# Attention with additive masks as 64-row products, and the diagonal fills of two heads side by side

**Profiler page.** One profiled execution on the slowest core, in us unless ns is written; L12 is line 12 of the kernel. 1 busy time (PEld: TensorE's weight loads), 2 busy tenths in 40 slices (PEclk: granted clock), 3 DMA queues, 4 the chain that ended last, 5 costly groups with the idle time before them and its releaser, 6 DMA issues. The chain is left out here.

```text
span 1345.1 us, 32608 instructions
## 1 busy us (share of the span) xinstructions
PE 1226.9 (91%) x13048; PEld 709.8 (53%) x13080; DVE 860.2 (64%) x1737; ACT 572.0 (43%) x857; POOL 253.0 (19%) x433
## 2 busy tenths in 40 slices
PE   6889999999999999889989977996899999979998
PEld 3523333333333333265656644443788888867775
DVE  7487888887888888057222263898566766664432
ACT  3416767777767777732223204563112111112221
POOL 4400010001000100020466500224311222300000
PEclk9959999999999999999999997998899999999999
DMA  4501211111222110060242230000200000000000
GB/s 128 77 2 17 41 29 27 28 27 27 38 39 32 27 29 4 8 218 0 69 143 87 77 123 0 1 1 0 81 4 4 3 4 4 3 3 0 16 16 32
DMA packets 33836, 49.47 MB, mean 37 GB/s; under 512 B 11995, under 2 KB 22331, under 8 KB 32955
## 3 DMA queue, kind: packets, MB, share of 16 engines
q1 hardware_dynamic: 29211, 36.55, 12.1%
q0 software_dynamic: 3744, 10.23, 2.4%
q10 hardware_dynamic: 768, 1.05, 0.2%
HBM read 23.63 MB, written 9.31 MB: 24 GB/s over the span
## 5 line engine op out<-in xcount | busy, mean ns | idle before, releaser
L671 DVE TENSOR_REDUCE at_block_max<-at_p_ring 128x4 f32<-128x512 f32 x576 | 367.8, 686 | 75.1 <-PE at_p_ring L577 42.6
L648 ACT ACTIVATE at_probs<-at_p_score,abias 128x1024 f32<-128x1024 f32 (+2 forms) x320 | 318.9, 1029 | 125.1 <-PE at_p_score L607 70.6
L577 PE MATMUL at_p_ring<-kt,qt 64*128 64x128 bf16 (+3 forms) x1152 | 187.2, 284 | 15.0 <-DVE at_block_max L671 6.9
L622 PE MATMUL at_p_out<-at_probs,at_vs 128*32 128x512 f32 (+3 forms) x1536 | 165.5, 503 | 0.4 <-ACT at_probs L648 0.4
L601 PE MATMUL at_p_score<-qt,kt 64*128 64x512 bf16 (+3 forms) x768 | 146.5, 332 | 5.7 <-ACT at_probs L648 4.8
L577 PEld LDWEIGHTS at_p_ring<-kt,qt 64*128 64x128 bf16 x1152 | 69.9, 95 | 126.9 <-DVE at_block_max L671 86.6
L714 POOL TENSOR_TENSOR at_shift<-shift,at_row_max 128x16 f32<-128x16 f32 x32 | 7.1, 222 | 422.8 <-DVE at_row_max L677 422.8
L601 PEld LDWEIGHTS at_p_score<-qt,kt 64*128 64x128 bf16 x768 | 38.4, 94 | 86.7 <-ACT at_probs L648 54.4
L2098 ACT COPY rc_ta<-rc_bank 128x256 f32<-128x256 f32 x32 | 10.4, 375 | 149.8 <-PE rc_bank L1852 149.8
L2240 PE MATMUL fi_p_in<-fi_xt,w_in 128*128 128x512 f32 x128 | 62.4, 611 | 0.7 <-ACT fi_xt L2276 0.7
L607 PE MATMUL at_p_score<-anticausal,ident 128*128 128x128 bf16 (+1 forms) x384 | 62.9, 246 | 0.0
(11 more groups left out here) (346 smaller groups left out, 2155.8 us busy)
## 6 DMA issues: line engine op xcount, KB each, us to landing
qt<-qparts SPq DMA_DIRECT2D x96, 64.0 KB, 2.5
kt<-kparts SPq DMA_DIRECT2D x96, 64.0 KB, 2.5
rows<-moe_chosen SPq DMA_DIRECT2D x4, 1024.0 KB, 4.8
w_routed<-in_w_routed_dram SPq DMA_DIRECT2D x1, 2816.0 KB
x<-in_x_dram SPq DMA_DIRECT2D x4, 512.0 KB, 8.9
moe_table<-rows SPq DMA_DIRECT2D x4, 512.0 KB, 2.7
out_dram<-x SPq DMA_DIRECT2D x4, 512.0 KB, 2.9
w_down<-in_w_down_dram SPq DMA_DIRECT2D x1, 1408.0 KB
```

The source lines that it names most:

```text
L577: mm = pe.matmul(bank[:, col:col + nb * P], qt[nxt][h * ROWS:(h + 1) * ROWS, pair, t * P:(t + 1) * P], kt[nxt][h * ROWS:(h + 1) * ROWS, pa ...
L622: mm = pe.matmul(p_out[32 * h:32 * h + 32, left(k):QC], vs[(now - e[2]) % BUFS][:, key, h, :], probs[g % PROBS][:, h % 2, at:at + w], star ...
L648: act.activation(probs[g % PROBS][:, :, 0:len(pairs) * w], p_score[g % 2][:, :, 0:len(pairs) * w], ACT.Exp, bias=abias[:, c * TPB + key:c ...
L671: dve.tensor_reduce(dst, src, AX.X, ALU.max).then_inc(s["fill_used"], 1)
```

**Old kernel.**

- median of 3 runs: 1333.31 us (1327.91 to 1334.1)
- profiled execution: span 1345.1 us; no time of its own beside the span is given
- busy in the span: TensorE 1226.9 us, TensorE weight load 709.8, VectorE 860.2, ScalarE 572.0, GpSimd 253.0
- costliest group: L671, the maxima of the banks: 576 instructions, 367.8 us on VectorE
- mean granted TensorE clock: 0.959

**Reference program.**

```python
def _L0_attn_ref(hidden_states, W_attn, b_attn, W_proj, b_proj):   # H = 32 heads, D = 8
    ...
    scores = jnp.einsum('bhqd,bhkd->bhqk', q, k) / jnp.sqrt(jnp.float32(D))
    causal = cols <= rows
    scores = jnp.where(causal, scores, jnp.float32(MASKED_BIAS))
    alibi = jnp.where(causal, (cols - rows).astype(scores.dtype), 0.0)
    scores = scores + alibi * m
    probs = jax.nn.softmax(scores, axis=-1)
    attn = jnp.einsum('bhqk,bhkd->bhqd', probs, v)
```

**Modification.**

1. A mask is no longer the identity (128 rows) times a 128-wide mask. It is a sum over 64 rows, for the left and the right 64 columns of each block ("side" 0 and 1): `mask_rows` is the stationary operand (64 rows, 128 outputs), `query_mask` (fills) or `key_mask` (scores) the moving one. For a fill it is two products of 4x64 columns per head, for a score group two products of 64 (narrow) or 2x64 (wide) columns per head. Both heads' halves of the rows hold the same numbers, so head 0's products run on rows 0 to 63 and head 1's on rows 64 to 127.
2. The masks of a score group are issued side by side: side 0 of head 0, side 0 of head 1, side 1 of head 0, side 1 of head 1.
3. The diagonal fills of a pair's two heads are one event for PE: it waits for both ring banks, then issues the eight fill products alternating between heads (and so banks and row halves), then the four mask products alternating. `slot_events` never parts them.
4. The constants come as one table `masks` of 128x768 fp32 in place of two of 128x128, and ACT prepares the bf16 copies with five casts in place of three.

```diff
@@ -397,6 +397,7 @@
 SLOTS = ROW_SLOTS * TPB
 PAIR_FILLS = 2 * len(FILLS)
 ROTATED = 0
+DIAGONALS = [n for n, fill in enumerate(FILLS) if fill[1] == "diagonal"]
 LOAD_GROUP = 2
 FILLS_PER_GROUP = [2, 5, 1, 1, 3, 0, 3, 0, 4, 1, 2, 1, 2, 2, 2, 1, 2, 2, 2, 0]
 assert sum(FILLS_PER_GROUP) == 2 * PAIR_FILLS
@@ -408,15 +409,19 @@
     order = [(ahead, n // PAIR_FILLS, n % PAIR_FILLS)
              for part, ahead, lo, hi in (("f", 1, 0, ROTATED), ("m", 1, ROTATED, 2 * PAIR_FILLS), ("n", 2, 0, ROTATED))
              for n in range(lo, hi) if part in kind]
-    ev, fill = [], 0
+    ev, fill, due = [], 0, 0
 
     def fills(count):
-        nonlocal fill
-        for one in order[fill:fill + count]:
-            ev.append(("fill",) + one)
-            if one[2] == PAIR_FILLS - 1:
-                ev.append(("max", one[1]))
-        fill += count
+        nonlocal fill, due
+        due += count
+        while fill < min(due, len(order)) or 0 < fill < len(order) and twin(fill):
+            ev.append(("fill",) + order[fill])
+            if order[fill][2] == PAIR_FILLS - 1:
+                ev.append(("max", order[fill][1]))
+            fill += 1
+
+    def twin(n):
+        return order[n][2] // 2 in DIAGONALS and order[n][2] % 2 == 1
...
@@ -566,21 +571,36 @@
                 if in_ring(e):
                     wait_bank(pe, ev, n, u, third)
                     bank = p_ring[ring_bank(e, third)]
-                if e[0] == "fill":
+                twin = e[0] == "fill" and e[3] // 2 in DIAGONALS
+                if twin and e[3] % 2 == 0:
+                    ahead, pair, f = e[1:]
+                    at, nxt = f // 2, (third + ahead) % BUFS
+                    if (pair, f) == (0, 0):
+                        pe.wait_ge(stack_loaded[nxt], turn(ahead) * (STACK_DMAS * 16) + STACK_DMAS * 16)
+                    wait_bank(pe, ev, n + 1, u, third)
+                    banks = bank, p_ring[ring_bank(ev[n + 1], third)]
+                    for i, (t, b0, _) in enumerate(FILLS[at][0]):
+                        for h in range(2):
+                            rows = slice(h * ROWS, (h + 1) * ROWS)
+                            pe.matmul(banks[h][:, i * P:(i + 1) * P], qt[nxt][rows, pair, t * P:(t + 1) * P],
+                                      kt[nxt][rows, pair, b0 * P:(b0 + 1) * P], start=i == 0, stop=False, skip_group_check=True)
+                    for side in range(2):
+                        for h in range(2):
+                            rows = slice(h * ROWS, (h + 1) * ROWS)
+                            mm = pe.matmul(banks[h][:, :].rearrange("p (b s c) -> p s b c", s=2, c=ROWS)[:, side, :, :],
+                                           mask_rows[rows, 0, side, :], query_mask[rows, side, :, :],
+                                           start=False, stop=True, skip_group_check=True)
+                            if side:
+                                mm.then_inc(s["fill_ready"], 1)
+                elif e[0] == "fill" and not twin:
                     ahead, pair, f = e[1:]
                     at, h, nxt = f // 2, f % 2, (third + ahead) % BUFS
-                    if (pair, f) == (0, 0):
-                        pe.wait_ge(stack_loaded[nxt], turn(ahead) * (STACK_DMAS * 16) + STACK_DMAS * 16)
                     col = 0
-                    blocks, where, _ = FILLS[at]
-                    for t, b0, nb in blocks:
+                    for t, b0, nb in FILLS[at][0]:
                         mm = pe.matmul(bank[:, col:col + nb * P], qt[nxt][h * ROWS:(h + 1) * ROWS, pair, t * P:(t + 1) * P],
                                        kt[nxt][h * ROWS:(h + 1) * ROWS, pair, b0 * P:(b0 + nb) * P],
-                                       start=col == 0, stop=where != "diagonal", skip_group_check=True)
+                                       start=col == 0, stop=True, skip_group_check=True)
                         col += nb * P
-                    if where == "diagonal":
-                        mm = pe.matmul(bank[:, :], ident16[:, :], causal16[:, :, :].rearrange("p b c -> p (b c)"),
-                                       start=False, stop=True, skip_group_check=True)
                     mm.then_inc(s["fill_ready"], 1)
                 elif e[0] == "shift":
                     pe.wait_ge(s["shift_ready"], (u + 1) * 2 if e[2] else (u + 1) * 2 + e[1] + 1)
@@ -602,10 +622,12 @@
                                            kt[now][h * ROWS:(h + 1) * ROWS, pair, key * P:(key + 1) * P],
                                            qt[now][h * ROWS:(h + 1) * ROWS, pair, (c + 1) * QC - w:(c + 1) * QC],
                                            start=i == 0, stop=not diag, skip_group_check=True)
-                    for h in range(2 if diag else 0):
-                        over = score[:, h, 0:len(pairs) * w].rearrange("p (i w) -> p i w", w=w)[:, :, 0:P]
-                        mm = pe.matmul(over, ident16[:, :], anticausal16[:, 0:len(pairs), :],
-                                       start=False, stop=True, skip_group_check=True)
+                    for side in range(2 if diag else 0):
+                        for h in range(2):
+                            rows = slice(h * ROWS, (h + 1) * ROWS)
+                            over = score[:, h, 0:len(pairs) * w].rearrange("p (i w) -> p i w", w=w)
+                            mm = pe.matmul(over[:, :, side * ROWS:(side + 1) * ROWS], mask_rows[rows, 1, side, :],
+                                           key_mask[rows, side, 0:len(pairs), :], start=False, stop=True, skip_group_check=True)
                     mm.then_inc(s["scores_ready"], 1)
                 elif e[0] == "pv":
                     k, unit = e[1], u - e[2]
@@ -735,8 +757,11 @@
             @block.scalar
             def _(act):
                 act.copy(ident16[:, :], ident[:, :])
-                act.copy(causal16[:, :, :], causal[:, :].unsqueeze(1).to_broadcast([P, QC // P, P]))
-                act.copy(anticausal16[:, :, :], anticausal[:, :].unsqueeze(1).to_broadcast([P, 2, P]))
+                act.copy(mask_rows[:, :, :, :], masks[:, :, 0:2 * P].rearrange("p k (s m) -> p k s m", s=2))
+                for side in range(2):
+                    cut = slice(2 * P + side * ROWS, 2 * P + (side + 1) * ROWS)
+                    act.copy(query_mask[:, side, :, :], masks[:, 0, cut].unsqueeze(1).to_broadcast([P, QC // P, ROWS]))
...
@@ -735,8 +757,11 @@
             @block.scalar
             def _(act):
                 act.copy(ident16[:, :], ident[:, :])
-                act.copy(causal16[:, :, :], causal[:, :].unsqueeze(1).to_broadcast([P, QC // P, P]))
-                act.copy(anticausal16[:, :, :], anticausal[:, :].unsqueeze(1).to_broadcast([P, 2, P]))
+                act.copy(mask_rows[:, :, :, :], masks[:, :, 0:2 * P].rearrange("p k (s m) -> p k s m", s=2))
+                for side in range(2):
+                    cut = slice(2 * P + side * ROWS, 2 * P + (side + 1) * ROWS)
+                    act.copy(query_mask[:, side, :, :], masks[:, 0, cut].unsqueeze(1).to_broadcast([P, QC // P, ROWS]))
+                    act.copy(key_mask[:, side, :, :], masks[:, 1, cut].unsqueeze(1).to_broadcast([P, 2, ROWS]))
 
             @block.vector
...
-                causal, anticausal = sba("causal", [P, P]), sba("anticausal", [P, P])
-                causal16, anticausal16 = sba("causal16", [P, QC // P, P], BF16), sba("anticausal16", [P, 2, P], BF16)
+                masks, mask_rows = sba("masks", [P, 2, 3 * P]), sba("mask_rows", [P, 2, 2, P], BF16)
+                query_mask, key_mask = sba("query_mask", [P, 2, QC // P, ROWS], BF16), sba("key_mask", [P, 2, 2, ROWS], BF16)
...
+    k, m, near = p[:, None] % ROWS, col, col[:, 0:ROWS]
+    below, above, own, last = m == k, m - ROWS == k, near > k, ROWS - 1
+    masks = np.concatenate([
+        below, above & (k < last) | (m < ROWS) & (k == last), NEG * own, NEG * (own | (k == last)),
+        below & (k > 0) | (m >= ROWS) & (k == 0), above, NEG * ((near < k) | (k == 0)), NEG * (near < k)], 1)
```

More of the change, by code:

```diff
@@ L490, in ring_place, with attention_phase @@
     return ring_count(by_scalar, u) + (1 + sum(in_ring(e) and (e[0] == "shift") == by_scalar for e in ev[:n]))
-def attention_phase(nc, ident, causal, anticausal, ident16, causal16, anticausal16, abias, shift0, qparts, kparts, v, qrows16, qt, kt,
+def attention_phase(nc, ident, masks, ident16, mask_rows, query_mask, key_mask, abias, shift0, qparts, kparts, v, qrows16, qt, kt,
                     stack_loaded, attn):
@@ L2436, in two_blocks_program @@
                     later = [
-                        (causal[:, :], d["causal"]), (anticausal[:, :], d["anticausal"]),
+                        (masks[:, :, :], d["masks"].rearrange("p (k c) -> p k c", k=2)),
                         (abias[:, :], d["abias"]), (shift0[:, :], d["shift0"]),
@@ L2445, in two_blocks_program @@
                                 chunks, weights, start_loaded, later)
```

(4 more changed lines are left out.)

**Forecast.** PE was taken to set the slot, with DVE next, 5.1 us below. Slots 35, first slot's half clock 1, fills alone 0.4 and last unit 1 sum to 37 us: median 1296, 8 in 10 within 1283 to 1319.

**Effect.** The kernel now needs 1.3% less time.

The changed kernel takes 1312.84 us in the median of four runs (1311.41 to 1315.53), the kernel before 1332.19 (1327.91 to 1334.10, four runs): a ratio of 0.987 [0.984, 0.989]. It is faster by 19.4 us, where 37 were forecast.

What follows compares the result with a forecast made beforehand.

Steps and rivals of the forecast that it cites:

- start, slot -1: Fills alone, bound by DVE at low clock: 0.8 us gained, 0.4 lost to preparation casts, net 0.4.
- last unit: Last unit, without fills: masks shorten, but ACT holds much of the path; bounds 0 and 3 us, 1 taken.
- steps 1 to 3: Per slot diagonal fill pairs save 3.24 us, narrow score masks 1.6, wide ones 1.2; PE's work falls by 6.0.
- first two rivals: Short products cost 0.056 us each whatever their half (1314, chance 0.10); the masks do not overlap (1310, chance 0.06).
- wait for DVE before the last twin: Between paired diagonal fills before score group 9, PE waits about a microsecond for DVE to free banks.
- walk: One slot followed event by event, with bank waits: 2.35 us gained, a slot of 27.3, DVE busy 90%.
- pv 11 0.5 us earlier: At the slot's start DVE begins its run of ten at +2.26 instead of +2.80 us, gain 0.54.
- step 4: All 15 attention slots gain 2.35 us each, 35 in all, plus 1 for the first, partly at half clock.
- fourth rival: PE idles 10% of the slot, mostly between 227.3 and 230, and the clock falls: 1352 us, slower; chance 0.06.
- third rival: PE, waiting for two banks, reaches paired diagonal fills only once DVE is empty: gain 16 us, 1317; chance 0.09.
- DVE alone: In the slots only DVE bounds: 5.1 us gained in each of 15, 77 in all, 1257 us; chance 0.04.
- Paced by number: Short products cost 0.056 us each whatever their half, so the gain falls by 18 to 19 us: 1314; chance 0.10.

Runs made afterwards that it cites:

- second profile of before: The kernel before, unchanged, profiled once more: 1329.4 us timed in one run, profiled span 1327.6 us.
- Short shift: The changed kernel with its loop written out and POOL's shift in one operation instead of five: 1293.8 us, ratio 0.972.
- busy shift: The changed kernel with four 128-row products of 512 columns added before PE waits for the shift of pair 1: 1310.1 us, ratio 0.984.
- scores only with the short shift: The kernel before with only the score masks as 64-row products, loop written out and POOL's shift in one operation: 1298.9 us, ratio 0.977.

**Why the prediction was right and wrong.**

The gain in the attention, step by step: the shift's transpose in slot 0 marks the start, that of each slot its end.

| step | forecast | measured |
|---|---|---|
| start, slot -1 | 0.4 | 1.0 (transpose at 94.77, after 93.77) |
| slot 0, partly at half clock | 3.35 | 3.3 (32.75 to 29.47) |
| 14 more slots | 33 | 15.8 (413.97 to 398.21) |
| last unit | 1 | 0.8 (28.2 to 27.4; 26.7 in the second profile of before) |

The last unit's 0.8 says little: the clock falls in it in the first profile of before and in the changed kernel, and not in the second profile of before.

**Right: the prices (steps 1 to 3).** The halves overlap in writing masks as in scores, the first two rivals are out: a twin 0.44 as forecast, a wide group 0.12 for 0.11, a narrow one 0.06 where 0.11 was taken. PE's busy time fell from 28.9 to 25.0 a slot, DVE's hardly, from 24.5 to 24.1. The Trainium skill's 81 ns for a 128-column product (TensorE: Matmul & The Clock Gate, Back-to-back issue gap) does not hold here: eight such products take 0.22 us, 28 ns each. The wait for DVE before the last twin is 0.80, forecast about a microsecond.

**Nearly right: the walk.** It gave 27.3 and an undisturbed slot takes 27.52, a gain of 2.1 for 2.35. It followed PE, DVE and ACT and left out POOL. Its first line, "pv 11 0.5 us earlier", has the fault in it: the transpose stands there, PE came to it earlier, and a chain with 0.66 us of cover became a wait of 1.10. From score group 0 to pv 11 it is 2.91 us (148.77 to 151.68) for 3.09, 0.18 instead of 0.54. Short shift shows its price, 27.81 to 27.18 when written out. Over 14 slots the 0.25 is 3.5 us.

**Wrong: step 4, "15 slots x 2.35 = 35".** It took every slot to be the undisturbed one. Of the 17 us missing, 3.5 are the walk's and 0.7 come from the last slots of before, which were shorter than 29.62 already; the other 12.9 are slots longer than 27.52, 10.8 of it in the six slots around the three turns, and 1.7 in two slots with waits of 0.78 and 0.90 for the DMA of the shift's rows. The change lets the loop grow from 1755 to 1947 PE instructions, and each turn then waits 2.2 to 2.4 us and runs 3.4 to 6.8 us at the 1.2 GHz level. Nothing in the trace of before shows this wait; the number of instructions, 32608 in the earlier trace rows, and the loop in the code were there, and the forecast counted products only by their time.

**The rivals.** The clock did fall, but the fourth rival had the wrong mechanism: falls follow the turns' waits. The Trainium skill (TensorE: Matmul & The Clock Gate, A second HAM failure mode: psum-queue depth-cycling), weighed there, describes swings from brief idling between groups of products; here PE idles 9% of the undisturbed slots and the clock is 1.00 in them. With the loop written out one slot has a fall, behind a wait of 1.17 for a late DMA. The third rival, a starved DVE, is out in the changed kernel: DVE waits 3.0 us a slot for products, less than the 4.2 of before. DVE alone does not bound it either, with 3.4 us of idle time in 27.5. Paced by number would have given 1314, near the measured time, for a reason that the starts exclude: a right total is no evidence.

**Open.** What holds the slot at 27.18 with 24.17 of DVE and 25.17 of PE in it (the walk's bank waits are argued, not shown); why written-out slots of the changed kernels are longer than looped ones (27.81 to 27.52, 27.18 to 27.02), when those of the kernel before are not (29.54 to 29.62); why PE at times has to wait 0.3 to 1.7 us for the DMA of rows; why a turn waits 1.8 us in one kernel and 3.5 in another. A loop of two slots or fewer instructions by other means was not tried.

**What to carry to other kernels.**

Count the instructions of a hardware loop's body per engine before adding short ones, and compare the packets of the instruction queue in the traces of both loops: cheap products can make each turn dear. When a bottleneck engine gets faster, list every chain that it waits for with its slack, the engines that are busy a tenth of the time too, and shorten those with less slack than the gain. Splitting a change shows where its worth lies: here the score masks have nearly all of it.

**What the runs showed of the hardware.**

- A loop turn of 1755 PE instructions costs no wait; in the six kernels with 1803 to 1971, PE waits 1.8 to 3.5 us at each turn, and in the changed kernel a turn reads 127 KB of instructions.
- The granted clock fell behind 17 of these 18 waits at turns (not behind the 2.86 at 207.44 in busy shift). Behind waits of 1.17 to 1.72 us for a DMA it sometimes fell (1.17 in the written-out change, 1.28 and 1.68 in busy shift) and sometimes did not (1.29 in the written-out change, 1.72 in scores only with the short shift). In slots with a tenth of idle time in pieces of 1.17 us and less, none of them for a DMA, it stayed at full.
- Four 64-row products of 64 columns on alternating halves hold PE for 0.06 us, 0.015 each, below the 0.028 of those with 128 columns.
